# Attention logits in two steps: one pass for the row maxima, then three transposed passes with the maxima added in PSUM

### Which function is being tuned?

```python
qp = layernorm(x) @ Wq.T                      # 8 batches, 112 tokens, 256 channels
idx = argmax(qp @ ctx.T, axis=-1)             # one of 375 context rows per token
mk, mv = split(ctx[idx] @ Wkv.T)              # one key and one value of 16 channels, shared by the heads
logits = einsum('bhld,bmd->bhlm', qh, mk) * scale   # 16 heads, 112 x 112
out = softmax(logits) @ mv                    # per head
x = x + out @ Wc.T
x = x + ffn(layernorm(x))                     # shared expert, and 2 of 8 experts per token
```

### What does the change do?

The keys are also kept unmasked, split into a high and a low part in the TensorE's single-pass float32 format (fp32r); so are the queries (ScalarE writes the high part, GpSimd the low). A first product of the high parts gives logits that serve for the row maxima alone. The negated maxima, split into two bfloat16 parts, are transposed by one product with an identity. A second set of products makes the logits transposed (keys as weights, queries masked by head as moving data) in three passes, high by high, low by high and high by low; small products with rows of ones add the maxima in PSUM. The exponential reads PSUM and writes the transposed map that the values want. The 8 transposes of each half, the subtraction and the copy out of PSUM are gone. ScalarE makes the masked queries, 4 instructions for each of the two parts. The hand-written orders are rearranged on all engines, in the expert layer's weight splitting too.

```diff
@@ TensorE
             def logits(b, ec):
                 pe.wait_ge(kv_sb, b + 1)
+                pe.wait_ge(q_hi_ready, b + 1)
...
-                    last = mm(bank(A0 + ec * RG + g, L, HPG * L), qT[r, ec, b * L:(b + 1) * L],
+                    last = mm(bank(A0 + ec * RG + g, L, HPG * L), q_hi[r, b % 2, ec, :],
                               keys[r, :, :].rearrange("p h m -> p (h m)"), start=True, stop=True, tile_position=(g * R, 0))
-            def probs_transpose(b, ec):
-                pe.wait_ge(probs_ready[ec], b + 1)
-                for h in range(ec * H // DC, (ec + 1) * H // DC):
-                    last = transpose(bank(A0 + h // HPG, L, L, h % HPG * L), probs[:, h, :])
-                last.then_inc(probsT_ps[ec], 1)
+            def max_transpose(b):
+                pe.wait_ge(masks_ready, 1)
+                for ec in range(DC):
+                    pe.wait_ge(max_ready[ec], b + 1)
+                mm(bank(M0, P, L), max_parts[:, :, :, :].rearrange("p g c j -> p (g c j)"), ident_bf[:, :],
+                   start=True, stop=True).then_inc(max_ps, 1)
+            def shifted_logits(b, ec):
+                pe.wait_ge(maxT_sb, b + 1)
+                pe.wait_ge(q_masked_hi, b + 1)
+                pe.wait_ge(q_masked_lo, b + 1)
+                R = P // RG
+                for m, (k_part, q_part) in enumerate(((keysT_hi, qm_hi), (keysT_lo, qm_hi), (keysT_hi, qm_lo))):
+                    for g in range(RG):
+                        r = slice(g * R, (g + 1) * R)
+                        mm(bank(A0 + ec * RG + g, L, HPG * L), k_part[r, b % 2, :],
+                           q_part[r, ec, :, :].rearrange("p h l -> p (h l)"), start=m == 0, stop=False, tile_position=(g * R, 0))
+                for h in range(HPG):
+                    for g in range(RG):
+                        at = g * R + ec * VW
+                        last = mm(bank(A0 + ec * RG + g, L, L, h * L), head_rows[at:at + 2 * HPG, h, :],
+                                  maxT[at:at + 2 * HPG, :], start=False, stop=h == HPG - 1, tile_position=(at, 0))
+                last.then_inc(shifted_ps[ec], 1)
@@ ScalarE
-            def take_probsT(b, ec):
...
+            def masked_high_queries(b):
...
+                for h in range(HPG):
+                    last = nc.scalar.activation(qm_hi[:, :, h, :], q_hi[:, b % 2, :, :], ACT.Copy, scale=head_mask[:, h:h + 1])
+                last.then_inc(q_masked_hi, 1)
...
+                copy(maxT[:, :], bank(M0, P, L)).then_inc(maxT_sb, 1)
...
-                nc.scalar.activation(pr, pr, ACT.Exp).then_inc(probs_ready[ec], 1)
+                nc.scalar.activation(probsT[:, hs, :].rearrange("p (a s) m -> p a (s m)", a=RG),
+                                     ps[0:L, A0 + ec * RG:A0 + (ec + 1) * RG, 0:HPG * L], ACT.Exp).then_inc(probsT_sb[ec], 1)
@@ VectorE
+                link(V.tensor_copy(keysT_hi[:, b % 2, :], bank(M0, P, L, KV_AT)))
+                V.tensor_tensor(keysT_lo[:, b % 2, :], bank(M0, P, L, KV_AT), keysT_hi[:, b % 2, :], ALU.subtract)
...
-                link(V.tensor_reduce(lm, part, AX_X, ALU.max))
-                V.tensor_tensor(probs[:, ec * n:(ec + 1) * n, :].rearrange("p (a h) m -> p a h m", a=RG), part,
-                                lm.unsqueeze(3).broadcast_to([L, RG, HPG, L]), ALU.subtract).then_inc(shifted[ec], 1)
+                link(V.tensor_reduce(lm, logits_ps[:, ec * RG:(ec + 1) * RG, :, :], AX_X, ALU.max, negate=True))
+                link(V.tensor_copy(max_parts[:, :, ec, 0:HPG], lm))
+                V.tensor_tensor(max_parts[:, :, ec, HPG:2 * HPG], lm, max_parts[:, :, ec, 0:HPG],
+                                ALU.subtract).then_inc(max_ready[ec], 1)
```

More of the change, by code:

```diff
@@ L188, in build @@
         ctx_flat = ctx_sb[:, :, :, :].rearrange("p b c d -> p (b c d)")
-        xg = ([sb(f"xg{u}", [P, D])[:, :] for u in range(RING)]
+        q_hi, keysT_hi, xg_room = same_place([("q_hi", [P, 2, DC, L], F32R), ("keysT_hi", [P, 2, L], F32R)], [("xg_room", [P, RING * D], F32)])
+        xg = ([xg_room[:, u * D:(u + 1) * D] for u in range(RING)]
               + [ctx_flat[:, SC * T + u * D:SC * T + (u + 1) * D] for u in range(XRING - RING)])
-        hid = sb("hid", [P, IPAD])
+        head_rows, maxT, max_parts, hid = same_place(
+            [("head_rows", [P, HPG, L], BF16), ("maxT", [P, L], BF16), ("max_parts", [L, RG, DC, VW], BF16)],
+            [("hid", [P, IPAD], F32)])
+        keysT_lo = sb("keysT_lo", [P, 2, L], F32R)
+        ident_bf = sb("ident_bf", [L, L], BF16)
+        head_of_row = sb("head_of_row", [P, HPG])
         x3 = x_all
@@ L263, in build @@
         logit_ps = [sem(f"logit_ps{h}") for h in range(DC)]
-        shifted = [sem(f"shifted{h}") for h in range(DC)]
-        probs_ready = [sem(f"probs_ready{h}") for h in range(DC)]
-        probsT_ps = [sem(f"probsT_ps{h}") for h in range(DC)]
+        masks_ready = sem("masks_ready")
+        q_hi_ready = sem("q_hi_ready")
+        q_lo_ready = sem("q_lo_ready")
+        q_masked_lo = sem("q_masked_lo")
+        q_masked_hi = sem("q_masked_hi")
+        max_ready = [sem(f"max_ready{h}") for h in range(DC)]
+        max_ps = sem("max_ps")
+        maxT_sb = sem("maxT_sb")
+        shifted_ps = [sem(f"shifted_ps{h}") for h in range(DC)]
         probsT_sb = [sem(f"probsT_sb{h}") for h in range(DC)]
@@ L495, in gather_best, with low_queries @@
                                         ).then_inc(best_landed[b % 2], 16)
+            def low_queries(b):
+                pool.wait_ge(q_hi_ready, b + 1)
+                if b == 0:
+                    pool.wait_ge(w_ps, 2)
+                else:
+                    pool.wait_ge(q_masked_lo, b)
+                nc.gpsimd.tensor_tensor(q_lo[:, :, :], qT[:, :, b * L:(b + 1) * L], q_hi[:, b % 2, :, :],
+                                        ALU.subtract).then_inc(q_lo_ready, 1)
             def norm2(b):
@@ L517, in _ @@
             gather_best(0)
+            low_queries(0)
             gather_best(1)
             gather_best(2)
+            low_queries(1)
+            low_queries(2)
             gather_best(3)
             gather_best(4)
+            norm2(0)
+            low_queries(3)
             split_shared(0)
-            norm2(0)
+            low_queries(4)
             gather_best(5)
+            split_tokens(0)
+            norm2(1)
             split_shared(1)
-            norm2(1)
-            split_tokens(0)
-            split_tokens(1)
             gather_best(6)
             norm2(2)
+            low_queries(5)
+            split_tokens(1)
             split_tokens(2)
             gather_best(7)
+            low_queries(6)
             norm2(3)
             split_tokens(3)
+            low_queries(7)
             norm2(4)
@@ L839, in _ @@
+            queries(2, 1)
+            logits(0, 0)
+            pe.wait_ge(best_at_ready, 2)
+            ctx_transpose(2, 0)
             pe.wait_ge(kvT_sb[1], 3)
             ctx_transpose(3, 1)
-            pe.wait_ge(best_at_ready, 2)
-            ctx_transpose(2, 0)
-            keys_values(0)
+            pe.wait_ge(q_sb, 6)
+            logits(0, 1)
+            best_transpose(1)
             scores(2)
-            logits(0, 0)
-            queries(2, 1)
+            pe.wait_ge(bestT_sb, 2)
@@ L847, in _ @@
+            max_transpose(0)
+            shifted_logits(0, 1)
+            keys_values(1)
+            shifted_logits(0, 0)
             pe.wait_ge(best_at_ready, 3)
             ctx_transpose(3, 0)
-            best_transpose(1)
             pe.wait_ge(kvT_sb[1], 4)
             ctx_transpose(4, 1)
[L852 to L858, removed]
@@ L859, in _ @@
-            pe.wait_ge(kv_sb, 2)
-            best_transpose(2)
-            probs_transpose(0, 1)
+            pe.wait_ge(probsT_sb[1], 1)
+            logits(1, 1)
+            pe.wait_ge(w_T, 4)
+            attend(0, 1)
             pe.wait_ge(probsT_sb[0], 1)
             logits(1, 0)
+            attend(0, 0)
+            best_transpose(2)
+            scores(3)
+            pe.wait_ge(bestT_sb, 3)
+            max_transpose(1)
+            pe.wait_ge(maxT_sb, 2)
+            keys_values(2)
@@ L864, in _ @@
+            shifted_logits(1, 1)
+            shifted_logits(1, 0)
+            pe.wait_ge(kv_sb, 3)
+            attended_transpose(0)
             pe.wait_ge(best_at_ready, 4)
             ctx_transpose(4, 0)
[L866 to L875, removed]
+            pe.wait_ge(probsT_sb[1], 2)
@@ L876, in _ @@
+            logits(2, 1)
+            attend(1, 1)
+            heads_transpose(0)
             pe.wait_ge(probsT_sb[0], 2)
             logits(2, 0)
+            attend(1, 0)
+            pe.wait_ge(headsT_sb, 1)
+            best_transpose(3)
+            scores(4)
+            pe.wait_ge(bestT_sb, 4)
+            max_transpose(2)
+            project(0)
+            pe.wait_ge(maxT_sb, 3)
+            keys_values(3)
             pe.wait_ge(best_at_ready, 5)
             ctx_transpose(5, 0)
-            attend(1, 0)
@@ L881, in _ @@
```

(311 more changed lines are left out.)

188 lines of the change are left out of this document (74 added, 114 removed).

### Where does the old version spend its time?

One profiled execution on the slowest core, in us unless ns is written; L12 is line 12 of the kernel. 1 busy time (PEld: TensorE's weight loads), 2 busy tenths in 40 slices (PEclk: granted clock), 3 DMA queues, 4 the chain that ended last, 5 costly groups with the idle time before them and its releaser, 6 DMA issues.

```text
span 243.8 us, 4505 instructions
## 1 busy us (share of the span) xinstructions
PE 220.4 (90%) x1485; PEld 180.1 (74%) x1486; DVE 161.4 (66%) x358; ACT 112.3 (46%) x206; POOL 91.7 (38%) x124
## 2 busy tenths in 40 slices
PE   7899999999999999999899998999999999998000
PEld 7675756774775778999696666999999999998000
DVE  5655887898799392559738999565555546554563
ACT  2552657565665778346419901333433333344020
POOL 5232013896535306540064000156555655333130
PEclk9999999999999999999999999999999999999655
DMA  6924668759293600000023000021222222100375
GB/s 188 256 70 148 173 229 271 225 199 300 83 332 113 198 0 19 23 19 0 3 65 87 0 0 3 0 82 62 72 73 71 74 59 73 46 0 0 95 210 151
DMA packets 20227, 24.81 MB, mean 102 GB/s; under 512 B 2671, under 2 KB 18319, under 8 KB 20208
## 3 DMA queue, kind: packets, MB, share of 16 engines
q1 hardware_dynamic: 17024, 18.32, 24.3%
q0 software_dynamic: 2400, 5.51, 7.5%
q10 hardware_dynamic: 784, 0.72, 1.1%
HBM read 20.87 MB, written 4.59 MB: 104 GB/s over the span
## 4 chain that ended last, share of the span: by engine, by line
PE 74%; DVE 15%; DMA 5%; issue 2%; SPq 1%; ACT 1%; DVEq 0%; POOLq 0%; ACTq 0%
PE ps L581 17%; PE ps L777 16%; PE ps L800 9%; PE ps L717 8%; PE ps L651 6%; PE ps L626 4%; PE ps L667 3%; PE ps L687 3%; PE ps L611 3%; DVE wg_lo L1580 3%; DVE wd_lo L1572 2%; DVE wu_lo L1576 2%; DMA wg_sb<-expert_rows 2%; DMA x_all<-in_x 2%; PE ps L640 2%
## 5 line engine op out<-in xcount | busy, mean ns | idle before, releaser
L554 POOL DMA_INDIRECT expert_rows<-y_sb,put_at x21 | 21.1, 1005 | 57.1 <-DVE y_sb L1564 57.1
L745 PE MATMUL ps<-swd_sb,ctx_sb 128*112 128x256 f32 (+1 forms) x96 | 23.7, 392 | 1.3 <-DVE attn_both L1527 1.0
L1548 DVE TENSOR_TENSOR hid<-ps,g_silu 128x352 f32<-128x352 f32 x21 | 11.0, 525 | 18.5 <-PE ps L777 18.5
L745 PEld LDWEIGHTS ps<-swd_sb,ctx_sb 128*112 128x112 f32 (+1 forms) x96 | 15.7, 176 | 8.8 <-issue 4.1
L1446 DVE TENSOR_REDUCE logit_max<-ps 112x8 f32<-112x896 f32 x16 | 17.4, 1088 | 5.1 <-PE ps L651 5.1
L1109 ACT ACTIVATE hidT_hi<-ps 128x384 fp32r<-128x384 f32 x21 | 10.3, 493 | 21.9 <-PE ps L581 21.9
L1109 ACT ACTIVATE attn_both<-ps 112x896 f32<-112x896 f32 (+2 forms) x22 | 16.7, 780 | 7.9 <-PE ps L581 7.9
L547 POOL DMA_INDIRECT xg<-normed_tokens,get_at x12 | 11.7, 977 | 19.9 <-DVE get_at L1543 16.1
L1214 ACT ACTIVATE g_silu<-ps 128x352 f32<-128x352 f32 x21 | 9.8, 464 | 19.8 <-PE ps L777 19.8
L1447 DVE TENSOR_TENSOR attn_both<-ps,logit_max 112x896 f32<-112x896 f32 x16 | 17.5, 1092 | 0.5
L1557 DVE TENSOR_TENSOR hidT_lo<-ps,hidT_hi 128x384 fp32r<-128x384 f32 x21 | 11.7, 558 | 8.2 <-ACT hidT_hi L1109 8.2
(11 more groups left out here) (186 smaller groups left out, 554.6 us busy)
## 6 DMA issues: line engine op xcount, KB each, us to landing
wg_sb<-in_L_ffn_wg SPq DMA_DIRECT2D x8, 352.0 KB, 3.9
wu_sb<-in_L_ffn_wu SPq DMA_DIRECT2D x8, 352.0 KB, 4.5
ctx_sb<-in_ctx SPq DMA_DIRECT2D x8, 256.0 KB
wd_sb<-in_L_ffn_wd SPq DMA_DIRECT2D x8, 256.0 KB, 4.5
ctx_sb<-in_ctx SPq DMA_DIRECT2D x8, 119.0 KB
normed_tokens<-xn SPq DMA_DIRECT2D x8, 112.0 KB, 2.5
wg_sb<-expert_rows SPq DMA_DIRECT2D x8, 112.0 KB, 3.7
out<-xn SPq DMA_DIRECT2D x8, 112.0 KB, 2.0
```

What stands on the lines that cost most here:

```text
L554: pool.indirect_dma_start(out=y_dram[:, :], out_offset=bass.IndirectOffsetOnAxis(ap=put_at[:, i:i + 1], axis=0), in_=y_sb[i % RING][:, :], ...
L745: last = mm(bank(DOWN_BANK[b % len(DOWN_BANK)], L, D), shT[at, c, b * L:(b + 1) * L], swd_sb[at, c, :], start=c == 0, stop=c == SC - 1, ti ...
```

### How fast was the old version?

| | |
|---|---|
| median of 3 runs | 244.32 us (242.54 to 244.95) |
| profiled execution | 245.57 us, span 243.8 us |
| TensorE (PE) busy | 220.4 us, 90% of the span |
| VectorE (DVE) busy | 161.4 us, 66% |
| ScalarE (ACT) busy | 112.3 us, 46% |
| GpSimd (POOL) busy | 91.7 us, 38% |
| granted TensorE clock | 0.967 of full speed over the span |

### What was predicted before the run?

The prediction took TensorE to bound the attention and left the expert layer unchanged: 244.3 us, less 6 for TensorE's relief, plus 2 for waits on ScalarE, gives 240.3 us, with a range of 235.5 to 245.5 us.

### Faster or slower?

The kernel now needs 3.9% more time.

The changed kernel takes 253.59 us (median of 4, 252.96 to 258.48) against 243.85 us before (a fourth run joined the three in the table above); the ratio is 1.0393, with a 95% interval of 1.0318 to 1.0468. It is slower by almost 4%, 9.7 us. Times are medians of all runs, while ratios leave out runs that fell in a slower state of the chip, as that of 258.48 us did. The profiled execution took 253.12 us, with a span of 251.4 us.

The account below looks back on a forecast made before the run.

Parts of the forecast that it names:

- The premise: Attention, 60 to 80 us: TensorE, busy all 20 us, ends last; the change is worth its work saved less new waits.
- short operations of about half: VectorE, per batch: loses two subtractions of 1.09 us and gains short operations of about half that.
- The strongest way to a slower time: ScalarE's queue becomes the limit: TensorE waits 0.6 us in each of 16 halves, 10 us lost against 6 gained, 248 us.
- The 2 us charged for ScalarE: Attention: ScalarE's order is fixed, so TensorE at times waits for the maxima or exponentials; 2 us added.
- The gain in TensorE's work: Logits' products in the attention: 1.1 to 1.6 us a half instead of 1.75, relieving TensorE of 2.4 to 10 us.
- two row groups run side by side in fp32r: Logits' products on TensorE: two row groups together cost some 0.08 us more than one.
- 0.21 to 0.29: TensorE, one fp32r pair of logits' products: a 448-column step takes 0.21 us, a second row group some 0.08 more.
- the 6 us of the sum: TensorE's relief in the attention as entered in the forecast, taken from the estimate of 2.4 to 10 us.

### Why was the prediction wrong?

The prediction was 240.3 us, with a range of 235.5 to 245.5 us and a chance of 0.14 for slower by over 1%; measured were 253.59 us.

**The main cause is a collision that the prediction had no term for.** The change puts two very small VectorE instructions behind each row maximum, a cast and a subtraction of 112 x 8 numbers that work on SBUF alone. Where GpSimd splits the shared expert's weights at that moment, in instructions of 1.35 and 3.17 us, they are held until GpSimd's instruction ends: three of them took 3.06, 1.04 and 2.02 us instead of 0.17. The maxima come late, TensorE waits 4.0 us for them, and after the second long gap its granted clock falls to half, 1.2 GHz, for over 6 us, which costs another 3.4 us by estimate from the granted clock. With nothing changed but the place of the maxima, PSUM instead of SBUF, all 32 instructions took 0.17 us, TensorE kept 2.4 GHz, and the kernel took 246.26 us: 7.3 of the 9.7 us lost. With the maxima left in SBUF and GpSimd's split cut into quarters it took 248.37 us, and the longest hold was 0.87 us.

The kernel before ran the same splits and escaped: its subtraction of the maxima took the logits from PSUM, 1.09 us each of the 16 times, and it had no cast of the maxima.

The Trainium skill says in SBUF — State Buffer, section "SBUF: two separate sides", that VectorE and GpSimd share one pair of ports as an exclusive lock, which goes to whichever starts first for its whole instruction, where VectorE's instruction is in a two-port mode or has two SBUF inputs while GpSimd's reads SBUF. The traces agree to 0.05 us: the held instructions end at 53.03, 62.78 and 66.05 us, GpSimd's at 53.00, 62.76 and 66.01. The Trainium skill's page VectorE: DVE Perf Modes, section "What auto-detection actually checks", ties the two-port mode, among other conditions, to a single source and a destination in SBUF; with the source in PSUM no cast here was held.

**The premise held only as long as TensorE was fed.** "What the change is worth is what it does to TensorE's work, less any new waits" was the right form: a new wait was the result. But the prediction took VectorE's new instructions as "short operations of about half" of the time that the subtractions took, which holds only while nothing delays them, and looked for waits at ScalarE only.

**The strongest way to a slower time was the wrong one.** The prediction named ScalarE's queue, with 248 us. The masking did cost as much as feared and more, 25.4 us of busy time. But with three quarters of it left out from the second batch on the kernel took 254.87 us, no less than 253.59; and with the maxima in PSUM as well 246.13 us against 246.26, with 14.3 us less work on ScalarE. The 2 us charged for ScalarE were not far off: with the maxima in PSUM, TensorE's listed waits for it are 0.4 + 0.4 + 0.3 + 0.2 = 1.3 us.

**The gain in TensorE's work did not come either.** From the products of the logits alone 2.4 to 10 us were estimated, and 6 taken. Measured, where TensorE has its full clock, are 0.38 us for the first product, 0.80 for the three passes, 0.34 for the products that add the maxima and half of 0.16 us for the transpose of the maxima, 1.60 us a half against 1.75: 16 x 0.15 = 2.4 us, the low end. That two row groups run side by side in fp32r was right: three pairs in a row take 0.80 us. But a pair that comes alone takes 0.38 us, not 0.21 to 0.29. And the prediction had no term for TensorE's other products. Up to the end of the attention the trace has TensorE busy for 104.89 us before and for 105.51 us with the maxima in PSUM, 0.6 us more, at full clock in both. So the other products together are booked about 3 us longer, and the 6 us of the sum came to nothing. Why they take longer isn't shown.

**What is left without the holds.** The kernel with the maxima in PSUM takes 246.26 us, 2.6 us more than before, so without the collision too it would have been about 1% slower and not faster. In the traces its attention ends at 109.8 us instead of 107.5. Of these 2.3 us 0.6 are the longer busy time of TensorE; the other 1.7 us are idle time, and the listed waits from 5 us to the end of the attention account for it, 2.6 us against 0.9: for the normalised tokens (0.8), ScalarE's copies and masks (1.3) and the maxima (0.3), with 0.2 us that are put down to no engine. Moving GpSimd's first subtraction away from VectorE's normalisation made those instructions faster, 1.38 instead of 2.49 us, and won nothing (247.00 us). With a third of the transposed passes left out, 3.2 us of TensorE's work, the attention ended 3.0 us earlier in the trace and the median fell by 0.55 us to 245.71. So TensorE again sets the pace of the attention in the traces; how much of a gain there reaches the end stays open.

### What carries over to other kernels?

Before small VectorE casts and subtractions with all their operands in SBUF are put on the critical path, look in GpSimd's timeline at what runs there at that time: they can be held for the rest of a GpSimd instruction, and the profile books that as a long busy time of a tiny instruction, not as a wait. A scratch tile in a free corner of PSUM took the hold away here, and shorter GpSimd instructions cut it to 0.87 us. A gap in TensorE's work can cost the gap and half the clock after it, as one of two gaps did here. And a saving counted on the changed products alone has to be checked against TensorE's busy time over the whole stage.

### What did the runs show of the hardware?

- A cast of 112 x 8 numbers took up to 2.02 us and a subtraction of the same size up to 3.06 us beside GpSimd's instructions, and 0.17 us in all 16 cases each with the maxima in PSUM. The norm's statistics of 112 x 256 numbers, from SBUF to SBUF, took 0.43 us beside GpSimd's subtraction of 3.18 us: they were not held.
- Two gaps in TensorE's work of the same length, 1.9 us each, had different effects: after the one that ended at 54.58 us the granted clock stayed at 1.00 up to 60 us, after the one that ended at 66.39 us it was 0.50 from 68 to 74 us. Why isn't shown by these runs.
- ScalarE's masking copy of 128 x 224 numbers, from SBUF and with a scale for each partition, costs 12.7 / 32 = 0.40 us when several follow each other.
